# Holding back the first key and value weight loads until half of the input has landed

## The edit

SyncE waits for the first half of the input (k = 0) before it issues the key and value loads of quad 0, and so all loads behind them in its queue. VectorE signals the low part of the first half by itself. The first query product begins on that signal, and waits for the second half before its matmuls of k = 1.

```diff
+        xt0_first = sem("xt0_first")
...
             load_first(Q)
             for k in range(KT):
                 sp.dma_start(xt_raw[0][:, k, :], x_t[slices(k, P), 0:GROUP]).then_inc(in_xt0[k], 16)
+            sp.wait_ge(in_xt0[0], 16)
             load_first(K)
             load_first(V)
             load_part(1, 0)
...
-            def project_qk(part, pair, g, quad, o):
+            def project_qk(part, pair, g, quad, o, rest=None):
                 for k in range(KT):
+                    if rest is not None and k == 1:
+                        pe.wait_ge(*rest)
                     mm = three(pe, o, quad_part(w_hi, quad, part)[:, k, slices(pair, P)],
...
-            pe.wait_ge(xt_ready, 1)
+            pe.wait_ge(xt0_first, 1)
             pe.wait_ge(q_split, 1)
             for f in range(4):
...
-                project_qk((Q, K)[f // 2], f % 2, 0, 0, pj_bank[f % 2][:, :])
+                project_qk((Q, K)[f // 2], f % 2, 0, 0, pj_bank[f % 2][:, :], (xt_ready, 1) if f == 0 else None)
...
             split_part(Q, q_split)
-            xt_low(0, 0, 1)
+            xt_low(0, 0, 1).then_inc(xt0_first, 1)
             xt_low(0, 1, 2).then_inc(xt_ready, 1)
```

## The computation

```python
x = layernorm(x + self_attention(x))      # 16 heads of 64, causal, with biases
x = layernorm(x + cross_attention(x, ctx))  # the mask leaves each query one key
x = layernorm(x + experts(x))             # 8 experts, the best 2 of each token, and a shared one
```

## Where the time went without the edit

| | |
|---|---|
| median of 3 runs | 493.24 us (491.02 to 493.31) |
| profiled execution | 490.75 us, span 489.0 us |
| TensorE busy | 457.6 us (94%) |
| VectorE, ScalarE, GpSimd busy | 313.6, 288.2, 166.8 us |
| first projection matmul begins | 9.78 us |
| first scores begin | 18.43 us |
| granted TensorE clock, 0 to 60 us | 1.00 of full speed |

### Profiler output for the unedited kernel

The page is one execution under the profiler, slowest core; times in us unless marked ns, Lnnn a source line. Parts: engine busy times, 40 slices in busy tenths (PEclk is TensorE's granted clock), DMA queues, the critical chain, the costliest instruction groups (busy, mean ns, idle before and its releaser), DMA issues.

```text
span 489.0 us, 11138 instructions
## 1 busy us (share of the span) xinstructions
PE 457.6 (94%) x3629; PEld 400.7 (82%) x3629; DVE 313.6 (64%) x1331; ACT 288.2 (59%) x911; POOL 166.8 (34%) x169
## 2 busy tenths in 40 slices
PE   6999989999999999999999999988997989999981
PEld 5887878988888888898888887877996879999961
DVE  4286675667675665696666768586976354444596
ACT  2577555675565765567657555673633354665555
POOL 1997390410002002111045344634204532434430
PEclk9999999999999999999999999999989899999997
DMA  7831121310000000020021222120123533333665
GB/s 235 280 113 44 58 88 44 130 44 1 25 22 0 2 12 34 24 65 1 1 66 45 77 82 81 44 67 23 55 67 110 171 101 91 119 120 110 223 230 192
DMA packets 26542, 40.33 MB, mean 82 GB/s; under 512 B 3199, under 2 KB 17555, under 8 KB 26483
## 3 DMA queue, kind: packets, MB, share of 16 engines
q1 hardware_dynamic: 21532, 27.88, 18.4%
q0 software_dynamic: 3408, 9.34, 5.1%
q10 hardware_dynamic: 1547, 2.40, 1.6%
HBM read 26.98 MB, written 12.63 MB: 81 GB/s over the span
## 4 chain that ended last, share of the span: by engine, by line
PE 75%; DVE 10%; ACT 10%; issue 2%; DMA 1%; another core or an unknown queue 0%; SPq 0%; ACTq 0%; DVEq 0%
PE bank L292 17%; PE bank L294 15%; PE bank L293 15%; PE bank L777 5%; PE bank L739 5%; PE bank L750 4%; ACT probs L1079 4%; PE bank L802 3%; PE bank L918 2%; PE bank L932 2%; PE bank L908 1%; DVE ot_lo L1331 1%; PE bank L825 1%; DMA xacc<-in_x_t 1%; DVE xt_lo L1277 1%
## 5 line engine op out<-in xcount | busy, mean ns | idle before, releaser
L1079 ACT ACTIVATE probs<-probs,negmax 128x128 f32<-128x128 f32 x256 | 99.6, 394 | 51.1 <-DVE negmax L1306 51.1
L292 PE MATMUL bank<-w_hi,ot_hi 128*128 (+1 forms) x284 | 83.6, 294 | 5.0 <-ACT qkv L1050 4.9
L293 PE MATMUL bank<-w_lo,ot_hi 128*128 (+1 forms) x284 | 81.1, 286 | 0.0
L294 PE MATMUL bank<-w_hi,ot_lo 128*128 (+1 forms) x284 | 80.8, 284 | 0.0
L1306 DVE CUSTOM_DVE_ANT_0 probs<-bank,mask 128x128 f32<-128x128 f32 x256 | 61.3, 285 | 16.5 <-PE bank L739 16.5
L562 POOL DMA_INDIRECT xg_dram<-xacc,place x32 | 31.8, 995 | 111.5 <-PE bank L750 41.1
L292 PE MATMUL bank<-xt_hi,w_hi 128*128 128x512 f32 x144 | 61.1, 424 | 2.9 <-DVE xt_lo L1277 1.9
L292 PEld LDWEIGHTS bank<-w_hi,ot_hi 128*128 128x128 f32 x284 | 54.9, 193 | 8.7 <-ACT qkv L1050 6.8
L1042 ACT ACTIVATE qkv<-bank,cols 128x512 f32<-128x512 f32 x64 | 42.1, 679 | 29.4 <-PE bank L294 29.3
L294 PE MATMUL bank<-xt_hi,w_lo 128*128 128x512 f32 x144 | 56.9, 395 | 0.0
L293 PE MATMUL bank<-xt_lo,w_hi 128*128 128x512 f32 x144 | 56.9, 395 | 0.0
(11 more groups left out here) (221 smaller groups left out, 1042.0 us busy)
## 6 DMA issues: line engine op xcount, KB each, us to landing
qkv<-xg_dram SPq DMA_DIRECT2D x39, 129.0 KB
ex_raw<-in_w_experts SPq DMA_DIRECT2D x18, 256.0 KB
w_raw<-in_w_quads SPq DMA_DIRECT2D x10, 256.0 KB, 6.8
xacc<-in_x SPq DMA_DIRECT2D x4, 512.0 KB, 3.8
ex_raw<-in_w_cross SPq DMA_DIRECT2D x4, 512.0 KB, 3.3
w_raw<-in_ctx_t_in ACTq DMA_DIRECT2D x4, 512.0 KB
w_raw<-in_w_quads SPq DMA_DIRECT2D x3, 512.0 KB, 6.4
xacc<-in_x_t SPq DMA_DIRECT2D x3, 512.0 KB, 5.8
```

The source lines that it names most:

```text
L292: pe.matmul(o, a_hi, b_hi, start=first, stop=False)
L293: pe.matmul(o, a_hi, b_lo, start=False, stop=False)
L294: return pe.matmul(o, a_lo, b_hi, start=False, stop=last)
L1079: nc.scalar.activation(tile, tile, ACT.Exp, scale=-1.0, bias=negmax[:, s.par, h, j:j + 1], accum_out=sums[:, s.par, h, j:j + 1]).then_inc( ...
```

## Expected

TensorE, busy for 94% of the span, was taken to set the pace: 1.3 us gained at the start, after a wait of about 1 us for keys, would be kept to the end, giving 491.8 us, range 489.4 to 493.6.

## Measured

About level: a run takes 0.41% less time than it did.

The changed kernel took 490.5 us (median of 20 runs, 488.2 to 492.19) against 492.51 us for the kernel before (20 runs, 489.68 to 494.81). The ratio is 0.9959, with a 95% interval of 0.9943 to 0.9975: some 2.0 us, or 0.41%, faster.

A forecast was written before the change was run, and what follows sets the result against it.

The forecast's parts named there:

- its own sum: At the start, the key product begins near 11.3 us instead of 12.67, leaving 1.3 us of gain, kept to the end.
- The second half lands earlier: Input's second half, no longer sharing DMA engines with five weight loads, lands near 6.6 us instead of 8.35.
- The first product can begin near 7.4: First half's three matmuls start behind the first subtraction near 7.4 us; query products end near 10.3, some 2.3 us earlier.
- The keys become the new limit: Key weights, issued at about 6.1 us, are ready at 11.3; TensorE waits about 1 us before the key product.
- the query load's 4.1 us: Query load's time from issue, 4.91 - 0.81, taken for the key load, so keys land near 10.2 us.
- GpSimd's splits come later: Next quad's subtraction ends near 17.2 us instead of 15.23, wanted near 18.2; later GpSimd work shifts equally, with room.
- two waits: In the first 20 us: second half's shared DMA transfer, and first-half matmuls waiting for the whole input; 1.3 us gained.

## Review

### Why the prediction was right, and what it did not see

The forecast was 491.8 us, 1.4 us below the 493.24 us then known for the kernel before (its own sum gives 1.3); measured were 490.5 us, 2.0 us below the 492.51 of twenty runs, inside the range. **The main cause is that the first product no longer waits for the whole input: it begins at 7.82 us instead of 9.78, 1.6 us of this reach the first scores (16.82 instead of 18.43), and TensorE, which sets the pace, still has 1.74 us of it at 331 us where the clock has not fallen until then.** The early start alone, with no load held back, is enough for the time: on one chip it took 489.17 us, the whole change 488.75 and the kernel before 491.04.

Point by point:

- *The second half lands earlier when the loads behind it are held back, near 6.6 us.* It did, but near 7.1. In four traces with all these loads held back, of three kernels, it was there by about 7.1; in four without a hold, of the kernel before and of the early start alone, at 7.9 to 8.4. The kernel before with four more warm-up matmuls had it by 6.3 and about 7 without a hold, so the hold is not the only thing that sets it. The Trainium skill, page "DMA: Bandwidth & Descriptors", section "Queues, rings and completion order", has each DMA engine consume a queue's descriptors in ring order, and adds that a later one may finish its write before an earlier one. No trace here shows the order inside one engine's queue. What the first eight traces show is that the same load, issued at the same point, lands about a microsecond apart with and without the hold; that the loads behind it take the DMA engines from it is argued and not shown.
- *The first product can begin near 7.4, the query products end near 10.3.* It began at 7.82 and they ended near 10.8, because the first half itself landed at 6.41 and not at 6.02. That goes with the hold: 6.30 to 6.41 in the four traces with all loads held back, 6.00 to 6.16 in the four without. Why is open.
- *The keys become the new limit, with 1 us of waiting, and 1.3 us are left.* The right wait, too large a size: the keys landed at 9.74, not 10.2, TensorE's weight loads stood idle for 0.46 us, and the key product began 1.72 us earlier. I had taken the query load's 4.1 us for the keys; they took 3.3 us from issue. That the first product came 0.4 us later than forecast made the wait shorter still, so two errors in part cancel. How sharp this limit is was shown by holding the loads until the second half had landed: in the traced execution, the slowest of twelve, the keys came at 12.35, TensorE idled for 2.72 us and went on at half the clock, and the scores began at 22.14; in the time no gain was left (495.1 us against 493.66).
- *GpSimd's splits come later, with room before their users.* For the next quad that held: its subtraction ends at 17.10 (forecast 17.2) and TensorE takes the weights at 17.91. That all later work has room was wrong. With the held-back loads but without the early start, GpSimd's late split met VectorE's split of the second token group near 41 us, and that took 2.36 us instead of 1.23; TensorE then waited 2.17 us instead of 1.03. In the first trace of the whole change it took 1.61, in the second 1.23. The Trainium skill, page "GPSIMD Engine Reference", section "1. Specifications", says that GpSimd shares its SBUF interfaces with VectorE, and that they contend when VectorE's instruction has two inputs in SBUF. This subtraction has two, and the trace agrees.
- *What the forecast did not contain is the clock.* It took the idle time before the first product at its length. In one of two traces of the kernel before, 2.48 us of idle time were followed by a stretch at half of full speed, 1.2 instead of 2.4 GHz (0.51 granted from 9 to 12 us), and the scores came 0.91 us later than in the other trace although the first product began 0.47 us sooner: 1.4 us lost. In no trace of the whole change or of the early start alone did the clock fall there; their longest waits at this place were 1.25 us. The Trainium skill, page "TensorE: Matmul & The Clock Gate", section "Part 1: The HAM clock gate", puts it as "the default state is throttled, and activity releases the throttle"; the trace agrees as far as the half clock followed idle time and full speed came back while TensorE worked (0.93 granted from 12 to 15 us). That this idle time costs clock in the timed runs on the whole is not shown: with it filled by four more matmuls in the kernel before, their mean clock hardly changed (0.9851 against 0.9848 on one chip, 0.9826 against 0.9822 on another).
- *The change takes two waits out of the start, and the gain is what both leave.* As a sum for the first scores this held; as a sum for the time it was not shown. Timed on one chip, the early start alone and the whole change are level (489.17 and 488.75 us against 491.04). On another chip the early start alone took 489.86 us against 493.66, the held-back loads alone 492.64. So a larger gain for the whole change than for the early start alone is not shown: the hold brings the scores forward and, by GpSimd's lateness, may give some of it back.

How much is order and how much clock can be read from the timed runs, each of which lists its span and its mean granted clock. The time lost to the clock is at most span x (1 - clock); the rest of the span is the order of the work. Means over the runs, us, plus or minus one standard error of the difference to the kernel before on the same chip (A, B or C):

| | clock before, with | lost to the clock | the rest |
|---|---|---|---|
| whole change, A | 0.9848, 0.9864 | -0.8 ± 0.5 | -1.8 ± 0.4 |
| early start alone, A | 0.9848, 0.9868 | -1.0 ± 0.6 | -1.3 ± 0.3 |
| before with the idle time filled, A | 0.9848, 0.9851 | -0.2 ± 0.5 | -1.2 ± 0.3 |
| before with the idle time filled, C | 0.9822, 0.9826 | -0.2 ± 0.5 | -1.2 ± 0.3 |
| early start alone, B | 0.9798, 0.9857 | -3.0 ± 0.5 | -1.2 ± 0.4 |
| held-back loads alone, B | 0.9798, 0.9829 | -1.6 ± 0.5 | -0.3 ± 0.3 |
| whole change, but key and value loads not held, B | 0.9798, 0.9845 | -2.4 ± 0.4 | -1.6 ± 0.3 |
| whole change, but held until the second half landed, B | 0.9798, 0.9815 | -0.8 ± 0.6 | +1.6 ± 0.3 |

The rest agrees with the traces for the whole change (1.61 and 1.86 us at the first scores). For the held-back loads alone it is far below the trace's 1.35 us at the first scores; in the trace 0.97 us of them are left at 46 us, behind the late subtraction. The clock's share is clear of its error only on chip B, where the kernel before ran at the lowest mean clock, for the three kernels that gained time there; for the whole change, timed on A, it is not shown. What sets it is open: filling the idle time before the first product left it within its error of nothing on both chips. It holds later falls too: near 70 us TensorE waits 1.4 to 2.4 us for an evacuation, and the clock fell there in some executions of the same program and not in others. In one of two traces of the whole change it was 0.67 from 70 to 75 us, and the lead over the first trace of the kernel before, 1.86 us at the first scores, was 0.35 at 331 us. The time lost to the clock spreads more between single runs of the kernel before than the rest does (standard deviations of 1.5 to 1.8 against 0.8 to 0.9 us), and that is why one pair of traces cannot price a change of 2 us.

Open are the second half's early landing in the kernel with four more warm-up matmuls, what moves the mean clock, and whether the hold by itself is worth anything beside the early start.

### What to carry to other kernels

A product that sums over its input in pieces should begin with the first piece that has landed: it costs one semaphore and takes the wait out of the chain. Holding back loads to clear the way for a transfer moves a price to whoever needs them next; read the first user of each held load, and the engines that run beside it later, before putting the wait in. Here the wait behind the key and value loads, which are needed first, brought the scores forward by 1.52 us without any wait for keys. For changes of half a per cent compare a landmark early in the trace with one before the first noisy stretch, and read the mean clocks of the timed runs beside the times.

### What the runs showed of the hardware that I had not expected

- A wait of 2.5 to 2.7 us of TensorE was followed by half the clock twice (0.51 from 9 to 12 us in one, 0.50 from 13 to 19 us in the other), where waits up to 1.95 us at the same place were not. Near 70 us the clock fell behind waits of 1.79, 2.01, 2.02 and 2.38 us in four of eleven traces, and stayed at full behind waits of 1.44 to 1.95 us in the other seven, so the length of the wait alone did not decide it. At half the clock the matmul of 512 columns comes every 0.43 us instead of 0.23.
- The key load of 256 KB took 3.3 us from its issue at 6.41 us, and 5.27 us from its issue at 7.06. ScalarE issues a bias load of 256 KB near it, at 7.17 and at 7.07: in the second case both started together. Whether that is the cause was not tested.
- One VectorE subtraction of 128x1024 took 1.23, 1.61 or 2.36 us by what GpSimd did beside it: 2.36 where both began at 40.70 and GpSimd's subtraction took its usual 1.29 us, 1.61 where GpSimd's copy had begun 0.08 us before it. In the second trace of the whole change the VectorE subtraction began first (40.21, GpSimd's copy at 40.22) and kept its 1.23 us; there GpSimd's copy took 1.68 us instead of 0.61.
